# A clear behind each gather of a graph attention stage, and two changes of order

## The diff under test

GpSimd: behind each of the first 16 gathers of a round there is now a memset of 128 x 256 float32 into a tile of its own. It isn't waited for, except that the 16th increments a semaphore which the next round waits on and clears. The wait for a quarter's buffer moves behind the previous quarter's last gather and memset, in program order. The first and last edge of a block are read from memory in the middle of the next block's gathers (behind the fifth gather), and no more ahead of each first round, where they weren't used. TensorE: the matmuls that select the maxima stand between the sums of the third and the fourth quarter of the block before, instead of behind both.

```diff
+            pause_done = sem("a_pause_done")
...
+            pause = phase.enter_context(nc.sbuf_tensor("a_pause", [P, T, 256], F32))
...
+                pool.sem_inc(pause_done, 1)
+
+                def gather(s, beside=None):
+                    found = None
                     before = count_of(pool, rounds[s])
+                    pool.wait_ge(pause_done, 1)
+                    pool.sem_clear(pause_done)
                     wait_apart(pool, record_loaded[s], before * 16 + 16, 16)
+                    wait_apart(pool, quarters_used[s], before * NQ + 1, 1)
                     for q, (j0, j1) in enumerate(QUARTERS):
-
-                        wait_apart(pool, quarters_used[s], before * NQ + q + 1, 1)
                         for j in range(j0, j1):
                             pool.indirect_dma_start(
                                 out=gathered0[s][:, j * TW:(j + 1) * TW], out_offset=None, in_=table0,
                                 in_offset=bass.IndirectOffsetOnAxis(ap=record[s][:, j, 0:1], axis=0),
                             ).then_inc(rows_gathered[s], 16)
+                            if j < T - 1:
+                                paused = pool.memset(pause[:, j, :], 0.0)
+                                if j == T - 2:
+                                    paused.then_inc(pause_done, 1)
+                            if j == j1 - 1 and q < NQ - 1:
+                                wait_apart(pool, quarters_used[s], before * NQ + q + 2, 1)
+                            if j == QUARTERS[0][1] and beside is not None:
+                                found = beside()
                     next_round(pool, rounds[s])
-
-                in_order_of_use(pool, gather)
+                    return found
+
+                def further(s, found):
+                    lo, hi = found
+                    with pool.If(hi > lo + RE):
+                        with pool.Fori(lo + RE, hi, RE):
+                            gather(s)
+
+                gather(0)
+                with pool.Fori(0, PAIRS - 1) as i:
+                    further(0, gather(1, lambda: edge_range(pool, 2 * i)))
+                    further(1, gather(0, lambda: edge_range(pool, 2 * i + 1)))
+                further(0, gather(1, lambda: edge_range(pool, BLOCKS - 2)))
+                further(1, edge_range(pool, BLOCKS - 1))
...
                     turn_carries(s, r)
                     if before is not None:
                         sums(before[0], before[1], 2)
+                    select_maxima(s, r)
+                    if before is not None:
                         sums(before[0], before[1], 3)
-                    select_maxima(s, r)
```

More of the change, by code:

```diff
@@ L807, in _ @@
                 rounds = counters(pool, "pool_rounds")
-                def gather(s, at):
+                pool.sem_inc(pause_done, 1)
+                def gather(s, beside=None):
+                    found = None
                     before = count_of(pool, rounds[s])
+                    pool.wait_ge(pause_done, 1)
+                    pool.sem_clear(pause_done)
                     wait_apart(pool, record_loaded[s], before * 16 + 16, 16)
+                    wait_apart(pool, quarters_used[s], before * NQ + 1, 1)
                     for q, (j0, j1) in enumerate(QUARTERS):
-                        wait_apart(pool, quarters_used[s], before * NQ + q + 1, 1)
                         for j in range(j0, j1):
```

## What the kernel has to compute

```python
s = jnp.einsum('nhc,nhc->nh', Qh, Kh) / jnp.sqrt(jnp.float32(HEAD_DIM))
alpha = jax.nn.leaky_relu(s[src] + s[dst], NEG_SLOPE)
m = jax.ops.segment_max(alpha, dst, num_segments=N)
e = jnp.exp(alpha - m[dst])
denom = jax.ops.segment_sum(e, dst, num_segments=N)
a = e / denom[dst]
msg = Vh[src] * a[:, :, None]
attn = jax.ops.segment_sum(msg, dst, num_segments=N).reshape(N, D_MODEL)
```

## Baseline

| what | value |
|---|---|
| kernel, median of 3 runs | 4864.74 us |
| profiled execution: time / span | 4876.84 / 4875.2 us |
| busy over the span: TensorE / VectorE / ScalarE / GpSimd | 76% / 45% / 26% / 59% |
| attention gathers (line 816): count, busy, idle before | 850, 810.8 us, 737.7 us |
| stretch 780 to 1600 us (attention): GpSimd / VectorE / TensorE / ScalarE busy | 605.0 / 633.6 / 590.5 / 231.1 us of 820 |
| the same stretch: TensorE's granted clock | 0.80 of full speed |

### Its profile

The page is one execution under the profiler, slowest core; times in us unless marked ns, Lnnn a source line. Parts: engine busy times, 40 slices in busy tenths (PEclk is TensorE's granted clock), DMA queues, the critical chain, the costliest instruction groups (busy, mean ns, idle before and its releaser), DMA issues. The chain is left out here.

```text
span 4875.2 us, 71948 instructions
## 1 busy us (share of the span) xinstructions
PE 3723.0 (76%) x16919; PEld 2476.7 (51%) x16920; DVE 2191.6 (45%) x7743; ACT 1267.9 (26%) x2537; POOL 2855.7 (59%) x3564
## 2 busy tenths in 40 slices
PE   3976477777777797587888887998989867676767
PEld 1223255555555586455656553444444435455555
DVE  6977677777777635322222213333333222222222
ACT  3952222222223225332332321111101111121211
POOL 4000377777777402466666645777777756666665
PEclk9999777787788797598989898999999988888878
DMA  4431234444444204676667656778787744444443
GB/s 148 173 122 57 78 109 113 111 112 111 113 111 112 67 0 124 169 193 191 193 191 195 190 155 211 243 242 246 238 247 243 230 149 133 138 134 135 140 128 117
DMA packets 357400, 745.11 MB, mean 153 GB/s; under 512 B 80862, under 2 KB 165852, under 8 KB 353953
## 3 DMA queue, kind: packets, MB, share of 16 engines
q0 software_dynamic: 200560, 514.17, 37.3%
q10 hardware_dynamic: 86354, 132.02, 8.6%
q1 hardware_dynamic: 70364, 97.55, 6.1%
HBM read 649.67 MB, written 93.84 MB: 153 GB/s over the span
## 5 line engine op out<-in xcount | busy, mean ns | idle before, releaser
L816 POOL DMA_INDIRECT a_gathered<-table,record x850 | 810.8, 954 | 737.7 <-issue 692.8
L1712 POOL DMA_INDIRECT l_gathered<-table,record x850 | 814.7, 958 | 443.2 <-POOL stats L1716 306.2
L2129 POOL DMA_INDIRECT l_gathered<-table,record x782 | 756.5, 967 | 310.4 <-issue 263.8
L2318 PE MATMUL bank<-l_gathered,l_onehot 128*125 128x512 f32 x1564 | 717.2, 610 | 101.6 <-DMA l_gathered<-table,record 83.2
L1920 PE MATMUL bank<-l_gathered,l_onehot 128*125 128x256 f32 (+1 forms) x1275 | 435.4, 501 | 409.1 <-DMA l_gathered<-table,record 409.1
L1140 PE MATMUL bank<-a_gathered,a_onehot 128*125 128x264 f32 x1700 | 524.8, 469 | 75.4 <-DVE a_gathered L944 75.4
L1920 PEld LDWEIGHTS bank<-l_gathered,l_onehot 128*125 128x125 f32 x1275 | 298.3, 244 | 524.4 <-DMA l_gathered<-table,record 458.0
L2318 PEld LDWEIGHTS bank<-l_gathered,l_onehot 128*125 128x125 f32 x1564 | 292.7, 191 | 503.1 <-issue 347.6
L1825 ACT ACTIVATE l_part<-l_packed 128x1000 fp32r<-128x1000 bf16 (+1 forms) x300 | 314.3, 1071 | 840.2 <-PE bank L1901 735.4
L1140 PEld LDWEIGHTS bank<-a_gathered,a_onehot 128*125 128x125 f32 x1700 | 377.3, 230 | 173.2 <-DVE a_gathered L944 50.6
L1901 PE MATMUL bank<-rows_first,l_part 125*125 125x512 f32 x1250 | 307.8, 405 | 30.4 <-ACT l_part L1825 30.4
(11 more groups left out here) (276 smaller groups left out, 5499.7 us busy)
## 6 DMA issues: line engine op xcount, KB each, us to landing
l_packed<-adjacency ACTq DMA_DIRECT2D x201, 250.0 KB, 4.6
adjacency<-d_stage SPq DMA_DIRECT2D x25, 1562.5 KB, 5.2
l_packed<-adjacency ACTq DMA_DIRECT2D x100, 281.2 KB, 3.4
l_gathered<-table,record POOLq DMA_INDIRECT x1632, 4.1
a_gathered<-table,record POOLq DMA_INDIRECT x850
table<-rows_first POOLq DMA_DIRECT2D x50, 250.0 KB, 3.4
table<-l_work ACTq DMA_DIRECT2D x50, 250.0 KB
l_source_rows<-table ACTq DMA_DIRECT2D x50, 250.0 KB
```

Source lines behind the costliest of these rows:

```text
L816: pool.indirect_dma_start(out=gathered0[s][:, j * TW:(j + 1) * TW], out_offset=None, in_=table0, in_offset=bass.IndirectOffsetOnAxis(ap=re ...
L1712: pool.indirect_dma_start(out=gathered[g][:, j, :], out_offset=None, in_=table, in_offset=bass.IndirectOffsetOnAxis(ap=record[k.t][:, j, 0 ...
L2129: pool.indirect_dma_start(out=gathered[:, j * w:(j + 1) * w], out_offset=None, in_=table, in_offset=bass.IndirectOffsetOnAxis(ap=record[t] ...
L2318: last = pe.matmul(total[0:NB, 0:w], onehot[t][:, j, :], rows[:, j, :], start=False, stop=(j == T - 1), skip_group_check=True)
```

## A guess before measuring

GpSimd was taken to bound the attention stage: steps of 0.95 + 0.32 + 0.09 = 1.36 us make a 23.1 us round, 1.1 us over 22.0, about 50 us in 50 blocks. Forecast 4915 us, range 4830 to 5030 us.

## Timing with the edit

The edit cost 2.4% of the run time.

The changed kernel takes 4983.44 us (median of 8 runs, 4976.9 to 4988.73), the kernel before 4864.85 us beside it (8 runs). The ratio is 1.0242, 95% interval 1.0231 to 1.0254: slower by 118.6 us, or 2.4 us for each of the 50 blocks.

What follows compares the result with a forecast made beforehand.

Steps and rivals of the forecast that it cites:

- What bounds the stage: Attention stage: GpSimd sets the pace, 17 gathers of 0.95 us with 0.30 us gaps; buffer waits vanish inside the longer round.
- Clear of about 0.32 us, starting behind the gather at once: GpSimd, attention rounds: each of 16 clears of 128x256 takes about 0.32 us and can start at once behind a gather.
- The gap behind a clear, taken as 0.09 us: GpSimd, between clear and next gather: about 0.09 us likeliest, half the 0.17 us behind an iota, giving a 1.36 us step.
- the round of 23.1 us: GpSimd, attention: 16 x 1.36 + 0.95 + 0.4 us, 1.1 us more than 22.0, about 50 us over 50 blocks.
- 0.3 us of register work at the border between two rounds, partly saved: GpSimd, round border: gap of 0.62 us, about 0.3 us extra; register work partly gone, 0.4 us put for the border.
- TensorE's earlier selection brings nothing: TensorE, attention: moving the selection earlier shortens a chain that no longer ends last, so it gains nothing.
- The way to the other side, 4845 us with the whole gap hidden: GpSimd, attention: clear hides all 0.30 us, step 1.27 us, round 21.7 us, no buffer wait, 4845 us; chance of faster 0.30.

## Review

### Why the prediction missed

**The cause.** Each of the 800 clears takes 0.33 us in GpSimd's own queue, and 0.16 us pass behind it before the next gather. Together that is 0.490 us, where the gap had been 0.304 us anyway: 0.186 x 800 = 149 us. In return GpSimd no longer waits for buffers, which had cost it 0.68 us a round, 34 us in 50 rounds. 149 - 34 = 115 us. The profiles show 115.4 us more from the first attention gather to the last, and the medians of the runs differ by 118.6 us (interval 112 to 124 us). With the clears put alone into the kernel before, it took 1.0242 times as long, the same as with the whole change; with everything but the clears it took 0.9994 times as long.

**What bounds the stage: mostly right.** The forecast held that GpSimd sets the pace with 17 gathers of 0.95 us and gaps of 0.30 us, and that the waits for buffers vanish inside a longer round. Both hold for the changed kernel: its round of 24.3 us is the sum of its steps, 16 x 1.445 + 0.95 + 0.30 = 24.4 us. For the kernel before it was only nearly so: in a round of 22.1 us GpSimd stood still for 0.68 us until TensorE had summed the quarter that was to be overwritten. So a mere shortening of GpSimd's steps would not have shortened the round by as much.

**Clear of about 0.32 us, starting behind the gather at once: right.** It takes 0.33 us, and starts when the gather ends.

**The gap behind a clear, taken as 0.09 us: this step failed.** The trace of before had one gap behind an instruction that isn't waited for, 0.17 us behind an iota. The forecast halved it, on the guess that the start of a program stretched it. Behind clears of 256 and of 128 columns it measured 0.16 us on average, and 0.17 to 0.18 us behind 16. The missing 0.07 us, 800 times, is 56 us; added to the 4915 us that were forecast it gives 4971 us, and the other 0.01 us of the clear 8 us more, 4979 us of the 4983.4 us measured. Two smaller slips cancel: the round of 23.1 us less 22.0 us is 55 us in 50 blocks, where 50 us were put, and the border was taken 0.1 us too long, 5 us in all. The direction was right, and the time lay within the range of 4830 to 5030 us, but 50 us of loss were forecast and 118.6 us came.

**0.3 us of register work at the border between two rounds, partly saved: wrong.** With the clears alone and the reads in their old place the border was 0.30 us, an ordinary gap. The 0.62 us were time for a buffer: TensorE's sum of the first quarter had ended at 1014.74 us, and the gather started at 1015.53 us. Wherever the border gap was over 0.31 us in the trace of before (30 of 44 borders), 0.78 to 0.80 us lay between that end and the gather. The profile named "issue" at this one, where the end came while the gather before was still running. As the waits vanished anyway, this cost the sum little.

**TensorE's earlier selection brings nothing: right, but for another reason too.** The forecast argued that the chain ends early in the longer round. Without clears, where the chain does matter, it brought nothing either: the selection was over at 1002.5 us and VectorE took it up at 1005.4 us, behind its own compares. That was 3.83 us behind VectorE's last step ahead of the selection, exactly as in the kernel before.

**The way to the other side, 4845 us with the whole gap hidden: no run showed it.** The narrowest clear tried, 16 columns, takes 0.135 us and has 0.17 to 0.18 us behind it, so it only equals the 0.30 us. Nor did the earlier selection end the waits for buffers, which that way counted on: without clears 0.62 us a round were left of 0.68 us.

**What held the round at 22 us before.** A buffer comes free about 22 us after its last gather: in the trace of before the round ending at 1014.9 us was summed as to its first quarter at about 1036.9 us, and its buffer's next gather started at 1037.7 us, again 0.79 us behind. At 30 of 44 borders it is this sum, then, that lets the round begin. Which part of the 22 us sets its length is not shown; no run shortened VectorE's part of it, for one. It fits that the reordered kernel without clears and the one with 16 columns stop at 22.0 and 22.1 us as well.

### What to carry to other kernels

Where an engine issues without pause, a filler in its queue costs its own time and the gap behind it, less the gap that it replaces; count it for one step from a row that has the same pair of instructions, and don't shave a measured gap on a guess. "Issue" next to a wait on a semaphore can be the wait itself: measure over many rounds how far the instruction starts behind the end of the work that it may wait for. If that distance is the same wherever the gap is long, it is the wait. Before moving one engine's work forward, look at when the reader takes it up: if the reader's own order has it busy until later, nothing is gained.

### What the runs showed of the hardware

Two gathers in a row have 0.30 us between them. A clear behind a gather has no gap before it, and 0.16 to 0.18 us behind it. So a clear of 16 columns nearly rides free (0.31 us in all), and 240 columns more cost 0.18 us each time (0.49 us in all). A gather that waits for TensorE's matmuls starts 0.78 to 0.80 us behind the end of the last of them.

Some of VectorE's copies and scalings got longer. Groups of VectorE from 780 to 1600 us, before and then after:

```profile
L935 DVE TENSOR_SCALAR a_alpha<-a_alpha 128x136 f32<-128x136 f32 x37 | 8.5, 231 | 1.3
L921 DVE CAST a_node_parts<-a_node_m 125x8 bf16<-125x8 f32 x37 | 6.9, 187 | 1.3
```

```profile
L960 DVE TENSOR_SCALAR a_alpha<-a_alpha 128x136 f32<-128x136 f32 x34 | 16.4, 482 | 1.2
L946 DVE CAST a_node_parts<-a_node_m 125x8 bf16<-125x8 f32 x34 | 13.5, 396 | 1.2
```

Their operands lie in SBUF alone. The timeline of after shows the cast beside a clear:

```profile
1027.51 0.40 DVE L946 CAST a_node_parts<-a_node_m 125x8 bf16<-125x8 f32 x1
1027.54 0.34 POOL L826 MEMSET a_pause<- 128x256 f32 x1
```

The cast ended with the clear, at 1027.9 us, and did 0.17 us of work in 0.40 us. So did 33 of its 34 instances from 780 to 1600 us, each 0.02 to 0.04 us behind the end of a clear. The scaling of line 960 fell beside a gather instead (1006.83 to 1007.33 us, the gather from 1006.60 to 1007.55 us), so not every longer operation is the clear's own doing. In 33 of 34 rounds it ended 0.21 to 0.23 us ahead of the end of a gather, and took 0.44 to 0.51 us. Probably, with GpSimd as the pace-maker, VectorE's operations meet the same moment of its cycle each round; no run tests that. A reduction that reads PSUM grew too, from 181 to 270 ns; its record overlaps that of the compare ahead of it, so the trace doesn't tell which of the two was held. The Trainium skill (SBUF — State Buffer, Who interferes with whom) says that VectorE in its two-port modes contends with GpSimd: whichever issues first has the ports that they share for its whole instruction, and the other waits. The cast's row agrees in that it ended with the clear. By the records it had started 0.03 us ahead of the clear, though, and was yet the one held; and no row says in which mode it ran. None of this has a part in the result: VectorE waited 4.0 us a round for rows.
